# First convolution of a two-layer network: softmax normalised once for eight rows, attention stored in one transfer

### Which function is being tuned?

```python
att = jnp.einsum('bhwc,oc->bhwo', x, w_qkv)              # x: 4 x 128 x 128 x 128, layer-normalised
att = att.reshape(B, N, HEADS, K2, K2).transpose(0, 2, 1, 3, 4)
att = jax.nn.softmax(att * scale, axis=-1)                # K2 = 9, HEADS = 4
v = patches.reshape(B, N, K2, Cc)                         # 3 x 3 neighbours
v = jnp.einsum('pij,bnpj->bnpi', w_v, v)
v = v.reshape(B, N, K2, HEADS, hd).transpose(0, 3, 1, 2, 4)
out = jnp.einsum('bhnpq,bhnqd->bhnpd', att, v)
...
for di in range(K):
    for dj in range(K):
        acc = acc.at[:, :, di:di + H, dj:dj + W].add(out[:, :, p])
        p += 1
y = acc[:, :, PAD:PAD + H, PAD:PAD + W].transpose(0, 2, 3, 1)
return jnp.einsum('bhwc,oc->bhwo', y, w_proj)
```

### What does the change do?

The two calls of `norms` (rows 0 to 3 after the maximum of row 5, rows 4 to 7 after the bands of quarter 1) become one call for all eight rows at the place of the second. Its tiles `part` and `total` double. The two stores of the attention become one of twice the size, and the counts of the semaphores follow.

```diff
-        part = sb("part", [128, 4, 4, NPH])
-        total = sb("total", [128, 4, NPH])
+        part = sb("part", [128, SROWS, 4, NPH])
+        total = sb("total", [128, SROWS, NPH])
...
-        DVE_CHAIN = 20
+        DVE_CHAIN = 15
...
-                    for part in range(2):
-                        sp.wait_ge(att_ready, s * 2 + part + 1)
-                        rows = slice(4 * part, 4 * part + 4)
-                        sp.dma_start(att_hbm[old][:, :, rows].rearrange("j g r x -> g j (r x)"),
-                                     att[:, rows].rearrange("t r q x -> t (r q x)")).then_inc(att_out[old], 16)
-                    sp.wait_ge(att_out[old], (it + 1) * 32)
+                    sp.wait_ge(att_ready, s + 1)
+                    sp.dma_start(att_hbm[old].rearrange("j g r x -> g j (r x)"),
+                                 att[:].rearrange("t r q x -> t (r q x)")).then_inc(att_out[old], 16)
+                    sp.wait_ge(att_out[old], (it + 1) * 16)
...
                         if r == 0:
-                            dve.wait_ge(att_ready, s * 2)
+                            dve.wait_ge(att_ready, s)
...
-                    def norms(g):
-
-                        rows = slice(4 * g, 4 * g + 4)
-                        e = expo[:, rows]
-                        dve.wait_ge(exp_ready, s * 2 + g + 1)
+                    def norms():
+
+                        e = expo[:]
+                        dve.wait_ge(exp_ready, s * 2 + 2)
                         then(dve.tensor_tensor(part[:], e[:, :, 0:4], e[:, :, 4:8], ALU.add))
                         then(dve.tensor_tensor(part[:, :, 0:2], part[:, :, 0:2], part[:, :, 2:4], ALU.add))
                         then(dve.tensor_tensor(total[:], part[:, :, 0], part[:, :, 1], ALU.add))
                         then(dve.tensor_tensor(total[:], total[:], e[:, :, 8], ALU.add))
                         then(dve.reciprocal(total[:], total[:]))
-                        dve.wait_ge(att_out[u], (it + u) * 32)
-                        dve.tensor_tensor(att[:, rows], e, bcast(total[:], 2, K2), ALU.mult).then_inc(att_ready, 1)
+                        dve.wait_ge(att_out[u], (it + u) * 16)
+                        dve.tensor_tensor(att[:], e, bcast(total[:], 2, K2), ALU.mult).then_inc(att_ready, 1)
...
                     logit_row(5)
-                    norms(0)
                     logit_row(6)
                     bands(1, 0)
                     logit_row(7)
                     bands(1, 1)
                     join_cols(0)
-                    norms(1)
+                    norms()
                     bands(2, 0)
                     bands(2, 1)
                     add_z(0)
```

### What does the profiler show before the change?

The page is one execution under the profiler, slowest core; times in us unless marked ns, Lnnn a source line. Parts: engine busy times, 40 slices in busy tenths (PEclk is TensorE's granted clock), DMA queues, the critical chain, the costliest instruction groups (busy, mean ns, idle before and its releaser), DMA issues. The chain is left out here.

```text
span 9220.1 us, 369245 instructions
## 1 busy us (share of the span) xinstructions
PE 7440.9 (81%) x141914; PEld 5663.8 (61%) x141914; DVE 6360.1 (69%) x22166; ACT 4884.0 (53%) x15035; POOL 2844.0 (31%) x2469
## 2 busy tenths in 40 slices
PE   6888888888888866393998979897989899895658
PEld 5667776776677742292666656665666566662248
DVE  8888887888878879802666656665666566668941
ACT  3444444444444433200887868786878688783300
POOL 0000000000000012202665656564656556562211
PEclk9999999999999975555999989998999899995555
DMA  3333333333333332330111111011111111112232
GB/s 79 92 93 89 93 92 92 91 92 91 93 91 87 94 85 80 84 109 17 27 25 34 25 32 30 23 31 26 30 30 30 29 27 25 34 25 69 82 99 65
DMA packets 1115597, 563.39 MB, mean 61 GB/s; under 512 B 455664, under 2 KB 1077812, under 8 KB 1113840
## 3 DMA queue, kind: packets, MB, share of 16 engines
q1 hardware_dynamic: 1109744, 535.27, 22.8%
q0 software_dynamic: 4096, 4.17, 0.2%
HBM read 375.83 MB, written 162.33 MB: 58 GB/s over the span
## 5 line engine op out<-in xcount | busy, mean ns | idle before, releaser
L1342 POOL TENSOR_TENSOR c_prob<-c_prob,c_inv 128x784 f32<-128x784 f32 x1024 | 1530.3, 1494 | 1487.0 <-DVE c_inv L1457 1487.0
L1539 ACT ACTIVATE c_prob<-c_score,c_low 128x196 f32<-128x196 f32 x4096 | 1815.4, 454 | 88.0 <-DVE c_low L1397 88.0
L528 PE MATMUL c_v_ps<-c_wv,c_xT 128*32 128x128 f32 x39168 | 1432.5, 283 | 163.4 <-issue 162.9
L440 ACT ACTIVATE c_V<-c_v_ps 128x512 f32<-128x512 f32 x1224 | 734.6, 600 | 1563.2 <-PE c_v_ps L528 1561.3
L528 PEld LDWEIGHTS c_v_ps<-c_wv,c_xT 128*32 128x32 f32 x39168 | 1170.0, 114 | 415.3 <-issue 290.3
L225 DVE TENSOR_TENSOR c_band<-c_A,c_mask 128x2016 f32<-128x2016 f32 x612 | 1365.6, 2250 | 0.6 <-DMA c_A<-att_hbm 0.6
L1579 PE MATMUL c_probT_ps<-c_ident,c_prob 128*98 128x128 f32 x8192 | 1137.4, 283 | 0.0
L1579 PEld LDWEIGHTS c_probT_ps<-c_ident,c_prob 128*98 128x98 f32 x8192 | 873.8, 130 | 239.8 <-issue 216.8
L1457 DVE RECIPROCAL c_inv<-c_total 128x4 f32<-128x4 f32 x1024 | 179.6, 175 | 1158.2 <-ACT c_prob L1539 634.3
L1527 ACT ACTIVATE c_probT<-c_probT_ps 98x512 f32<-98x512 f32 x1024 | 613.0, 599 | 582.8 <-PE c_probT_ps L1579 582.8
L1397 DVE CUSTOM_DVE_ANT_0 c_score<-c_score_ps,c_bias_in 128x196 f32<-128x196 f32 x3072 | 906.6, 351 | 0.0
(11 more groups left out here) (203 smaller groups left out, 12532.8 us busy)
## 6 DMA issues: line engine op xcount, KB each, us to landing
att_hbm<-c_att SPq DMA_DIRECT2D x136, 648.0 KB
c_A<-att_hbm SPq DMA_DIRECT2D x1088, 72.0 KB, 2.3
c_xs<-x SPq DMA_DIRECT2D x72, 512.0 KB, 4.6
c_xin<-xp SPq DMA_DIRECT2D x69, 512.0 KB, 5.8
c_xres<-xp SPq DMA_DIRECT2D x68, 512.0 KB
x<-c_xout SPq DMA_DIRECT2D x68, 512.0 KB
f_xg<-x SPq DMA_DIRECT2D x68, 512.0 KB, 4.1
f_xg<-out SPq DMA_DIRECT2D x68, 512.0 KB, 4.0
```

The lines of the kernel that those rows point to most:

```text
L440: act.activation(dst.rearrange("p j c -> p (j c)"), v_ps[f % 2][:], ACT.Copy).then_inc(v_kept, 1)
L528: last = pe.matmul(v_ps[f % 2][32 * p:32 * p + 32, C * t:C * t + C], xT[slot - 2][di][:, 4 * j + dj:4 * j + dj + 4, :].rearrange("c w r -> ...
L1342: pool.tensor_tensor(prob[m % 4][:], prob[m % 4][:], bcast(inv[m % 4][:], 2, NKEY), ALU.mult).then_inc(prob_ready, 1)
L1539: last = act.activation(prob[m % 4][:, p, :], score[m % 2][:, p, :], ACT.Exp, bias=low[m % 4][:, p:p + 1], scale=-1.0, accum_out=total[m % ...
```

### What were the times without the change?

| what | value |
|---|---|
| time, median of 3 (lowest to highest) | 9226.78 us (9221.49 to 9232.55) |
| profiled execution: its own time | 9221.83 us |
| profiled execution: span | 9220.1 us |
| TensorE matmul busy | 7440.9 us (81%) |
| VectorE busy | 6360.1 us (69%) |
| ScalarE busy | 4884.0 us (53%) |
| GpSimd busy | 2844.0 us (31%) |
| band building on VectorE (612 operations) | 1365.6 us, mean 2250 ns |

### What happened to the run time?

Run time went up by 3.8%.

The changed kernel takes 9578.28 us (median, 9565.8 to 9586.25) against 9228.37 us: ratio 1.038, 95% interval 1.0365 to 1.0396, slower by 350 us. The loss lies in the first convolution: its last logits are made at 3647.4 us of the span instead of 3314.9, 332 us later, while the whole span grew by 344 us. Over 68 steps 350 us are 5.1 us a step.

The account below looks back on a forecast made before the run. It took the ring of work between TensorE and VectorE in the first convolution as the bound: 2.5 us a strip over 68 strips, 170 us, the later store overlapping and not added in full. It predicted 9400 us, range 9270 to 9530.

Parts of the forecast that it names:

- The direction: Whole kernel: slower with chance 0.80, same 0.07, faster 0.13.
- Both waits that the prediction named: First convolution: TensorE's for the residual add (32.5 us already); the ninth band's for the last load, up to 13 us later.
- The costs of the operations: VectorE's normalisation: about 0.15 us plus 1.05 ns an element; 4.4 us for four rows, 7.8 us estimated for eight.
- the longer group: Normalisation after the last exponentials: stretch grows 3.5 us, 2.5 us a strip left, 170 us over 68 strips.
- The later store: Attention store: half took 9.5 us, both could take 19; last load up to 13 us later, overlapping, not added in full.
- the time that VectorE gains early: Where VectorE came late to the second group, the missing first gives some back: 3.5 us becomes 2.5 a strip.
- The case for faster: Exponentials and TensorE keep pace, store spreads over more engines, 0.9 us a strip kept: 61 us, about 9166 us; faster 0.13.
- The saving on VectorE, 0.9 us a step: Merging the normalisations in the first convolution saves VectorE about 0.9 us a strip; 61 us if kept.

### Why was the prediction wrong in size and right in direction?

- **The main cause.** The change made the store of the attention start whole after the last row is normalised. It takes 19.3 us from issue to the first load that waits for it, where the second half alone had taken 10.1 us and the first half had gone out 12 us earlier, hidden. The loads of the attention then land so late that VectorE's bands wait for them, 189.7 us in 2000 us against 0.6 before, and store, loads, the ninth band (which needs the last of these loads) and normalisation form a ring of 53.5 us a step where the step had been 48.6. The store made late alone, with the normalisation untouched, took 9525 us against 9201, ratio 1.0355; the whole change is 1.038.
- **The second cause, hidden under the first.** The eight-row group stands between the last exponentials and the residual add that TensorE waits for. With the stores cut into four transfers in both kernels, and no wait for the loads left in either, the one with the late merged group took 9482 us and the one with two groups in their old places 9244 us: 238 us, 3.5 us a step. With that group moved behind the residual add the ratio to the kernel before came down from 1.0304 to 1.0113.
- **They do not add.** The late store costs 3.55%, the late group 2.58% (1.0304 less 1.0046), together they would be 6.1%; the change costs 3.8%. So taking the length of the store out of the changed kernel brought it only from 1.038 to 1.0304. This fits two rings of which the longer one sets the step while the shorter one passes inside its waits; how they share the step was not measured apart.
- **The direction: no luck.** Both waits that the prediction named grew: in 2000 us TensorE's for the residual add went from 32.5 to 73.6 us, VectorE's for the loads from 0.6 to 189.7 us.
- **The costs of the operations: right.** Rates from two sizes gave 7.8 us for the eight-row group; it measured 7.84 us (2858 + 1953 + 1357 + 758 + 459 + 458 ns).
- **The step that failed: the store was left out of the sum.** The only term in the prediction's sum was the longer group, 3.5 us a step cut to 2.5 us, which made 170 us. The later store stood there in words, as something that overlaps and is not added in full, and so at nothing. But of two rings that overlap the longer one has to be taken, and that was the store's: 19.2 us of store, 15 to the last landing, 2.3 for the ninth band and 17.3 from there to the next store give 53.8 us a step. With the store alone made late the step measured 52.9 us on the mean. The numbers for it (9.5 us for half a store, counted there from the end of its issue, and up to 13 us later for the last load) stood in the prediction without being carried round the ring.
- **The term that was in the sum: too small as well, and for another reason than its length.** The prediction let the time that VectorE gains early give back 1 us of the 3.5. With the stores cut into four transfers, the late merged group cost 3.5 us a step against two groups in their old places. But this does not bear out the longer stretch microsecond for microsecond: both groups late and separate made the stretch 4.5 us longer and cost about 2.3 us a step (ratio 1.0215 against 1.0046), so part does come back. With the merged group VectorE also stood 1.7 us a step for the last exponentials (0.2 with two groups in their old places), a wait that the prediction did not count. That the cost equals the 3.5 us by which the stretch was to grow is chance, as far as these runs show.
- **The case for faster.** It counted on the store spreading over more engines. It did not: the DMA share was 0.22 over the whole store, as it had been 0.25 while the second half was stored before.
- **The saving on VectorE, 0.9 us a step: real and worthless here.** In the store's ring the merged group (7.8 us) stands where, with the store alone made late, both separate groups stand (8.8 us). But the merged one waited 50.4 us in 2000 us for the last exponentials, 1.3 us a step, and the separate ones not at all, which uses the saving up. With the stores cut into four transfers merging even cost: with both groups late but separate the ratio was 1.0215, merged 1.0304.

### What carries over to other kernels?

Where a merged operation waits for the last of its inputs, price it from that last input to the next consumer, and not by the busy time saved: an early part that ran inside another engine's time was free. Do the same for the transfer behind it: halves that go out early hide half of the transfer, and one whole transfer at the end puts all of it into the step. When two chains both get longer, write each one out as a ring, from one event to the same event of the next step, and take the longer ring.

### What did the runs show of the hardware that was not expected?

**The store used about a quarter of the 16 DMA engines' time, whole or in halves.** The whole store ran at DMA shares of 0.22 to 0.26 between 2060 and 2075 us (stretch and its length, then busy time of PE, PEld, DVE, ACT, POOL with their counts, granted clock, DMA share, GB/s):

```profile
2060.00:2065.00 5.00, 2.85 (x36) 2.46 (x28) 5.00 (x5) 0.00 (x0) 0.00 (x0) 0.71 0.26 70
2065.00:2070.00 5.00, 4.13 (x156) 3.65 (x152) 2.17 (x2) 2.52 (x5) 0.90 (x2) 0.95 0.25 97
2070.00:2075.00 5.00, 4.34 (x185) 3.41 (x181) 1.61 (x6) 3.11 (x6) 0.00 (x0) 1.00 0.22 86
```

Before, the second half alone ran at 0.25 (2057.5 to 2065.5 us), so merging did not lower the store's rate; it only put the whole of it where it could no longer hide. Cut into four transfers of 32 partitions, with the same bytes and the same rows, the share was 0.89 and the store took 7.3 us instead of 19.3. The Trainium skill (DMA: Bandwidth & Descriptors, Why a DMA increments its semaphore by 16 and not by 1) states that a transfer uses the largest number of engines, at most 16, that divides the slowest dimension of both sides. By that rule the whole store, whose outer dimension in DRAM is 4, gets 4 engines, and each of the four transfers, 32 on both sides, gets 16; the shares agree with it.

**TensorE's granted clock fell after the waits.** Stretches of one step of the changed kernel (columns as above: the clock stands ahead of the DMA share):

```profile
2055.00:2057.20 2.20, 2.20 (x84) 1.76 (x75) 2.20 (x2) 0.88 (x2) 0.00 (x0) 1.00 0.04 7
2057.20:2059.50 2.30, 0.08 (x1) 0.00 (x0) 2.30 (x3) 0.92 (x3) 0.00 (x0) 1.00 0.17 36
2059.50:2062.30 2.80, 0.63 (x33) 0.51 (x33) 2.80 (x4) 0.00 (x0) 0.00 (x0) 0.97 0.21 52
2062.30:2064.30 2.00, 2.00 (x12) 1.78 (x12) 2.00 (x1) 0.00 (x0) 0.00 (x0) 0.50 0.33 86
2064.30:2066.00 1.70, 1.70 (x53) 1.61 (x56) 1.70 (x2) 0.00 (x0) 0.00 (x0) 0.64 0.21 67
```

TensorE stood for 2.2 us waiting for a band, worked 0.6 us and stood for another 2.2 us waiting for the residual add. When it went on, the clock was granted at 0.50, 1.2 GHz, and the eight projection matmuls took 2.05 us where those ahead of the waits, at full clock, had taken 1.16:

```profile
2047.80 1.16 PE L573 MATMUL c_z_ps<-c_wproj,c_Y 128*128 128x128 f32 x8
...
2062.30 2.05 PE L573 MATMUL c_z_ps<-c_wproj,c_Y 128*128 128x128 f32 x8 [2.15 <-DVE c_xout L338]
```

Between 500 and 2900 us the mean granted clock is 0.95 before, 0.92 in the changed kernel, 0.91 with the store alone made late, 0.90 in the changed kernel with its store cut, and 0.95 again with the normalisation then moved behind the residual add. A matmul takes 1984.21 us / 70,687 = 28.1 ns on the mean before and 1877.21 us / 64,190 = 29.2 ns in the changed kernel, about 1.7 us over the roughly 1,440 of one step. How much of these 1.7 us lies on the ring was not separated.

**A faster store that nobody waited for did not come free.** With both stores of the kernel before cut into four each, the time went up by 0.46% (0.29 to 0.63), although VectorE had waited for the loads only 0.6 us in 2000 us before the cut. No run isolates the reason.
